# Two chained attention layers on eight cores: u's products cut into pieces among the opening's row tiles

## The chip, the cores and the metric

The kernel runs on the 8 cores of one Trainium2 chip, all with the same program and different data. The metric is the device time of the slowest core, in microseconds (us), as the median of several runs.

## What is computed

The input x has 4 images of 256 channels and 64 x 64 = 4096 positions. Layer 0 is a self-attention over positions with 32-channel queries and keys, layer 1 a second one with biases on the result of the first. Cut to what matters:

```python
q = einsum('dc,bcn->bdn', q_weight, x); k = einsum('dc,bcn->bdn', k_weight, x)   # d = 32
v = einsum('oc,bcn->bon', v_weight, x)
x1 = gamma0 * einsum('bcj,bij->bci', v, softmax(q.T k)) + x                      # layer 0
f, g, h = wf x1 + bf, wg x1 + bg, wh x1 + bh                                     # each 32 channels
x0 = einsum('bck,bqk->bcq', h, softmax(f.T g))
out = gamma1 * (wv x0 + bv) + x1                                                 # layer 1
```

Arithmetic is fp32. A product that must be exact is made from a high and a low part of its operand in the fast fp32r format ("hi" and "lo").

## The kernel before, in words

Two cores share an image. A core owns 2048 positions (4 blocks of QB = 512, units 0 to 3) and also works on the other core's 4 blocks (units 4 to 7) as far as layer 1 needs them: for these it does not need all 256 channels of x1, but only their products g and h with 64 channels. "u" is that shortcut: w_u = v_weight times (wg, wh), and u = w_u x has 64 channels for each of the 32 tiles of 128 positions. u_st keeps its hi and lo parts. The names are st, acc_own, mx and rest for four PSUM tensors of two banks each; acc and aux are the two halves of rest.

Every engine has its own hand-written instruction list, and semaphores tie them together. The stages are these.

**Opening.** x arrives in 8 blocks, own and other in turn (ARRIVAL). For block i: TensorE projects queries and keys into st (`project_qk`, L574). ScalarE copies the hi parts out (`stack_hi`, L887 to L891, two copies a block). GpSimd copies one third of the stacked operand (`copy_qk`, L491 or L495). VectorE makes the lo parts from st and hi (`stack_lo`, L1034 and L1038: one for an other block, two for an own one). Then come 4 row tiles (`row_tile`, L617): scores of 128 queries of unit 0 against the block's 512 keys. Each is followed by its maximum on VectorE (`rowmax`, L1065) and its sum of exponentials on ScalarE (`rowsum`, L904), after which its bank is free. Last come 4 pieces of u's product (`project_u`, L588, 64 columns wide), two blocks to a bank of acc_own; ScalarE and VectorE split the first two banks into hi and lo inside the opening (`split_u`), VectorE the other two behind it (`take_u`). From the 20th row tile on, TensorE runs each row tile twice (L608, the first result is overwritten).

**Handover.** VectorE joins the maxima of unit 0 (`maximum`), TensorE turns them (`turn_max`, L625) and ScalarE puts them into two extra rows of q_stack (`put_max`, L922).

**Main loop of layer 0**, over 276 tiles t. For each, TensorE computes the scores of 128 keys against 512 queries (`scores`, L645, 5 tiles ahead), ScalarE exponentiates them (e_t, L939), two engines make p_hi and p_lo, and TensorE adds them to the sums (`sums`, L665 to L667: six matmuls for an own unit). Who makes p_hi and p_lo is written by hand, one letter a tile, in the string SPLITS: a is ScalarE then GpSimd, b ScalarE then VectorE, c VectorE then GpSimd, d VectorE for both. Row tiles of the next units are spread over the tiles; those of unit 4 (L611) take two banks each and lie in tiles 0 to 12. GpSimd also splits the transposed x in 16 pieces (`split_xt`, L478 and L480), which sums needs two tiles at a time.

**Layer 1** follows with the same kinds of steps and is not touched.

## Time and profile before

| | |
|---|---|
| median of 3 runs | 620.19 us (618.86 to 620.3) |
| profiled execution, its own time | 621.27 us |
| span of its slowest core (core 3) | 619.3 us |
| spans of the other cores | 613.7 to 617.6 us |
| TensorE busy | 586.8 us (95%) |
| ScalarE, VectorE, GpSimd busy | 74%, 74%, 68% |

The profile is one execution. The span runs from the first to the last instruction of the slowest core; the time of the execution holds about 2 us around it. Busy time is time in which an engine executes something; the granted clock says which of TensorE's two speeds held (1.00 is 2.4 GHz, 0.50 is 1.2 GHz).

### The profile page before, as it was taken

To read this page: it belongs to the slowest core of one execution; us is meant where nothing else is said; L and a number is where in the kernel's file an instruction comes from. 1 tells how busy PE (TensorE), PEld (TensorE's weight loads), DVE (VectorE), ACT (ScalarE), POOL (GpSimd) and SP (SyncE) were. 2 spreads that over 40 slices of the span, in tenths; PEclk is the share of its full clock that TensorE was granted. 3 is DMA by queue.
4 is the path that set the end of the run, shared out by engine and by line. 5 is a ranking of instruction groups with operands and counts; after the bars stand their busy time and mean duration, and the time that the engine had idled before them with its cause. 6 is when DMAs were issued, how large, how long until landed. Compare 5 with 4: busy or idle time off the path is not lost.

```text
span 619.3 us, 7870 instructions; the slowest of 8 cores (613.7 to 619.3 us)
## 1 busy us (share of the span) xinstructions
PE 586.8 (95%) x2552; PEld 394.9 (64%) x2552; DVE 460.8 (74%) x765; ACT 459.1 (74%) x991; POOL 422.5 (68%) x344
## 2 busy tenths in 40 slices
PE   7998999999989999998999999899989999999896
PEld 3786777677757777776777777677746444444331
DVE  1887898978797797679879878478768786877433
ACT  2887889998879999889999878766656554445561
POOL 3178997983759677768888756655729645557693
PEclk9997999999999999999999999899998998999998
DMA  8920000000000000000000000000000000000001
GB/s 220 311 75 2 0 1 1 1 0 2 0 1 1 1 1 2 0 2 0 1 1 2 0 2 0 1 1 2 1 1 0 1 1 2 17 18 18 17 18 51
DMA packets 5031, 11.92 MB, mean 19 GB/s; under 512 B 800, under 2 KB 1152, under 8 KB 4480
## 3 DMA queue, kind: packets, MB, share of 16 engines
q1 hardware_dynamic: 4992, 11.44, 6.0%
q8 instruction: 20, 0.33, 0.2%
q14 instruction: 19, 0.16, 0.1%
HBM read 9.34 MB, written 2.10 MB: 18 GB/s over the span
## 4 chain that ended last, share of the span: by engine, by line
PE 74%; DVE 12%; ACT 6%; issue 4%; POOL 2%; DMA 2%; SPq 0%; POOLq 0%; ACTq 0%
PE mx L617 11%; PE acc_own L665 8%; PE st L645 8%; PE acc_own L666 7%; PE acc_own L667 7%; PE rest L762 6%; DVE negmax L1065 6%; PE rest L682 4%; PE rest L683 4%; PE st L737 2%; PE acc_own L737 2%; PE st L574 2%; PE acc_own L588 2%; ACT mx L904 2%; PE rest L691 2%
## 5 line engine op out<-in xcount | busy, mean ns | idle before, releaser
L543 POOL TENSOR_TENSOR p_lo<-e_t,p_hi 128x512 fp32r<-128x512 f32 x220 | 286.4, 1321 | 110.7 <-DVE p_hi L1100 80.2
L1065 DVE TENSOR_REDUCE negmax<-mx 128x1 f32<-128x512 f32 (+1 forms) x344 | 235.6, 699 | 96.1 <-PE mx L617 92.2
L939 ACT ACTIVATE e_t<-st 128x512 f32<-128x512 f32 x256 | 154.0, 603 | 30.6 <-PE st L645 29.9
L904 ACT ACTIVATE mx<-mx,negmax 128x512 f32<-128x512 f32 (+1 forms) x216 | 147.9, 685 | 38.1 <-DVE negmax L1065 36.6
L617 PE MATMUL mx<-k_stack,q_stack 96*128 96x512 f32 x336 | 137.2, 424 | 8.2 <-ACT mx L904 5.1
L552 POOL TENSOR_TENSOR s<-e 128x512 f32<-128x512 f32 x64 | 83.7, 1336 | 46.0 <-PE rest L768 45.8
L1100 DVE TENSOR_REDUCE p_hi<-e_t 128x512 fp32r<-128x512 f32 x160 | 108.1, 677 | 5.6 <-ACT e_t L939 5.2
L665 PE MATMUL acc_own<-p_hi,xt_hi 128*128 128x512 f32 x256 | 107.6, 420 | 1.1 <-DVE y L1123 1.0
L645 PE MATMUL st<-q_stack,k_stack 98*128 98x512 f32 x256 | 105.4, 414 | 2.2 <-ACT e_t L939 1.5
L666 PE MATMUL acc_own<-p_hi,xt_lo 128*128 128x512 f32 x256 | 101.5, 396 | 0.0
L667 PE MATMUL acc_own<-p_lo,xt_hi 128*128 128x512 f32 x256 | 101.2, 395 | 0.0
L617 PEld LDWEIGHTS mx<-k_stack,q_stack 96*128 96x128 f32 x336 | 62.9, 190 | 53.8 <-DVE negmax L1065 18.4
L944 ACT ACTIVATE p_hi<-e_t 128x512 fp32r<-128x512 f32 x95 | 60.7, 639 | 0.0
L645 PEld LDWEIGHTS st<-q_stack,k_stack 98*128 98x128 f32 x256 | 49.1, 192 | 17.9 <-ACT e_t L939 5.0
L665 PEld LDWEIGHTS acc_own<-p_hi,xt_hi 128*128 128x128 f32 x256 | 48.8, 191 | 15.2 <-POOL p_lo L543 4.1
L666 PEld LDWEIGHTS acc_own<-p_hi,xt_lo 128*128 128x128 f32 x256 | 49.1, 192 | 12.4 <-issue 2.2
L682 PE MATMUL rest<-p_hi,u_st 128*128 128x512 f32 x127 | 54.1, 426 | 2.2 <-POOL p_lo L543 1.6
L667 PEld LDWEIGHTS acc_own<-p_lo,xt_hi 128*128 128x128 f32 x256 | 48.3, 189 | 11.9
L965 ACT ACTIVATE e<-st 128x1024 f32<-128x1024 f32 x32 | 32.7, 1022 | 30.5 <-PE st L737 30.5
L683 PE MATMUL rest<-p_lo,u_st 128*128 128x512 f32 x127 | 50.4, 397 | 0.0
L965 ACT ACTIVATE e<-acc_own 128x1024 f32<-128x1024 f32 x32 | 32.7, 1023 | 18.9 <-PE acc_own L737 18.5
L768 PE MATMUL rest<-s,ones 128*32 128x512 f32 x90 | 46.2, 612 | 0.0
(137 smaller groups left out, 670.8 us busy)
## 6 DMA issues: line engine op xcount, KB each, us to landing
xt_raw<-in_xt SPq DMA_DIRECT2D x4, 1024.0 KB, 18.5
x_own<-in_x SPq DMA_DIRECT2D x4, 512.0 KB, 9.6
x_oth<-in_x SPq DMA_DIRECT2D x4, 512.0 KB, 11.1
out<-y SPq DMA_DIRECT2D x8, 256.0 KB, 2.4
w_vn_sb<-in_w_vn SPq DMA_DIRECT2D x1, 256.0 KB, 6.0
w_v_sb<-in_w_v SPq DMA_DIRECT2D x1, 256.0 KB, 17.7
w_all_sb<-in_w_all SPq DMA_DIRECT2D x1, 224.0 KB, 3.6
w_fgh_sb<-in_w_fgh SPq DMA_DIRECT2D x1, 96.0 KB, 9.5
```

Of the source, the lines that this page charges most:

```text
L543: eng.tensor_tensor(p_lo[:, t % RING, :], e_t[:, t % RING, :], p_hi[:, t % RING, :].bitcast(F32), ALU.subtract).then_inc(lo_ok["pool"], 1)
L552: eng.tensor_tensor(s2[:, w % SRING, :], e1[:, w % WRING, 0:QB], e1[:, w % WRING, QB:2 * QB], ALU.add)\
L617: eng.matmul(row_bank(k), qs[0:STACK, block_at * QB + s * P:block_at * QB + (s + 1) * P], keys[0:STACK, at(c)], start=True, stop=True).the ...
L645: eng.matmul(st[:, t % 2, :], ks[0:KROWS, j * P:(j + 1) * P], qs[0:KROWS, at(unit)], start=True, stop=True).then_inc(st_psum, 1)
L665: eng.matmul(acc_own[:, c, :], x_hi, hi, start=(j == 0), stop=False)
L666: eng.matmul(acc_own[:, c, :], x_lo, hi, start=False, stop=False)
L667: mm = eng.matmul(acc_own[:, c, :], x_hi, lo, start=False, stop=(j == KT - 1))
L682: eng.matmul(acc[:, 0, :], u_st[:, j, :], hi, start=(j == 0), stop=False)
L904: eng.activation(row_bank(k), row_bank(k), ACT.Exp, bias=negmax[:, kind, s, c:c + 1], accum_out=lpart[:, kind, s, c:c + 1]).then_inc(rowsu ...
L939: eng.activation(e_t[:, t % RING, :], st[:, t % 2, :], ACT.Exp).then_inc(exp_ok, 1)
L1065: eng.tensor_reduce(negmax[:, maxima_of(unit), s, c:c + 1], row_bank(k), AX.X if unit != NOWN else AX.XY, ALU.max, negate=True)\
L1100: return eng.tensor_reduce(out, in_, AX.X, ALU.max)
```

## The change

It rewrites the opening and the first tiles behind it.

- TensorE's opening follows the strings OPENING, one a block, a letter a step: r is a row tile, p a projection for the block after next, u the next piece of u's product. 26 of the 32 pieces lie in the strings, 3 come behind the last row tile, 1 behind `turn_max`, 2 behind the first two `scores` (U_BEHIND). The pieces are 96 columns wide where 64 hold data (WU; the other 32 are zeros and are overwritten by the next piece), but for the last of each bank.
- The first two row tiles of the kernel now stand ahead of the third projection. Row tiles rotate over three banks (ROW_BANKS); the fourth, acc, and both of acc_own hold u (`u_bank`). The doubled row tiles are gone.
- ScalarE makes one copy a block instead of two; GpSimd makes two instead of one, from it. VectorE's lo part of the block waits for GpSimd's copies. Both engines do the next block's parts in the middle of a block's row tiles (LO_AT).
- `split_u` comes later (behind blocks 5 to 7), `take_u(3)` behind the first tiles' splits. `turn_max(0)` writes to a bank of st. The unit-4 rows start in tile 1, and the first one on acc waits for all of u.
- Only 2 score tiles precede the loop, 3 stand in tile 0, two in tile 1 (RAMP), then one a tile. The first 64 letters of SPLITS are other ones.
- The first 1 MB of the transposed x is loaded ahead of the last three blocks of x, and GpSimd splits 5 of its pieces in the opening instead of 3; 5 instead of 6 are issued ahead of the loop.

```diff
-XT_FIRST = 6
+XT_FROM, XT_FIRST = (3, 5)
...
+WU = 3 * D
+ROW_BANKS = (0, 1, 3)
+OPENING = ('rrprur', 'ruurrpr', 'rpruruuruu', 'rrprr', 'ruurpruur', 'rrpruru', 'urruuurruuu', 'rrruuruuu')
+U_BEHIND = (3, 1, 99)
+U_HI, U_LO = ({5: 0, 6: 1}, {6: 0, 7: 1})
+RAMP = (5,)
+U_LAST = 0
+LO_AT, MX_FIRST, ROWS_FROM = (2, 1, 1)
...
-plan_maximum(NOWN, spread(by_pair(NOWN), [SLOT[0, j] for j in range(SKEW - 7)], ROWS_AT))
+plan_maximum(NOWN, spread(by_pair(NOWN), [SLOT[0, j] for j in range(ROWS_FROM, SKEW - 7)], ROWS_AT))
...
-        return (k % 4,)
+        return (ROW_BANKS[k % len(ROW_BANKS)],)
     if ROWS[k][0] == NOWN:
-        return (0, 1) if k % 2 == 0 else (2, 3)
+        return (0, 1) if k % 2 == 0 or k < FIRST_ROWS + MX_FIRST else (2, 3)
...
+FIRST_ON_ACC = next(k for k in range(len(ROWS)) if 2 in banks_of(k))
...
-SPLITS = ("acaccccccccccccccccccadaccccccccccccccacaccaccabccbbbdccbcacccac"
+SPLITS = ("dacaaacccbdcacacadcccacacaccacccccccccccaadadacabdacbcbbbcacccac"
...
+        def u_bank(m):
+            return acc[:, 0, :] if m in (0, 3) else acc_own[:, m - 1, :]
...
+        def max_bank(unit):
+            return st[:, 1, :] if unit == 0 else aux[:, 0, :]
...
-            for i in range(2, NBLK):
+            for i in range(2, 5):
                 load_x(ARRIVAL[i])
-            for i in range(3):
+            load_xt(0)
+            for i in range(5, NBLK):
+                load_x(ARRIVAL[i])
+            for i in range(1, 3):
                 load_xt(i)
...
+                eng.wait_ge(qk_hi, i + 1)
                 if n >= NOWN:
-                    eng.wait_ge(qk_hi, 2 * i + 1)
-                    eng.tensor_copy(ks[D:2 * D, cut], ks[0:D, cut].bitcast(F32)).then_inc(k_copied, 1)
-                    eng.wait_ge(k_copied, n - NOWN + 1)
+                    k = raw[STACK:P, at(n - NOWN)]
+                    eng.tensor_copy(ks[0:D, cut], k).then_inc(k_copied, 1)
+                    eng.tensor_copy(ks[D:2 * D, cut], k).then_inc(k_copied, 1)
+                    eng.wait_ge(k_copied, 2 * (n - NOWN + 1))
                 else:
-                    eng.wait_ge(qk_hi, 2 * i + 2)
-                    eng.tensor_copy(qs[2 * D:3 * D, cut], qs[0:D, cut].bitcast(F32)).then_inc(q_copied, 1)
-                    eng.wait_ge(q_copied, n + 1)
+                    q = ks[2 * D:3 * D, cut].bitcast(F32)
+                    eng.tensor_copy(qs[0:D, cut], q).then_inc(q_copied, 1)
+                    eng.tensor_copy(qs[2 * D:3 * D, cut], q).then_inc(q_copied, 1)
+                    eng.wait_ge(q_copied, 2 * (n + 1))
...
                 copy_qk(i)
-                if i >= NBLK - 3:
-                    split_xt(i - NBLK + 3)
-            eng.wait_ge(xt_ok, 3)
+                if i >= XT_FROM:
+                    split_xt(i - XT_FROM)
...
-                    eng.wait_ge(qk_hi, 2 * (i - 1))
...
-                    elif m >= 2:
-                        eng.wait_ge(u_ok, i - 2)
+                        eng.wait_ge(zeroed, ZEROED)
+                    elif m == 3:
+                        eng.wait_ge(u_ok, 2)
                 to = (i % 2 * SUB + s) * 2 * D
+                cols = min(WU, QB - to)
                 for k in range(CT):
-                    mm = eng.matmul(acc_own[:, m % 2, to:to + 2 * D], x_of(n)[:, k, s * P:(s + 1) * P],
-                                    w_u[:, k, :], start=(i % 2 == 0 and s == 0 and k == 0),
+                    mm = eng.matmul(u_bank(m)[:, to:to + cols], x_of(n)[:, k, s * P:(s + 1) * P],
+                                    w_u[:, k, 0:cols], start=(i % 2 == 0 and s == 0 and k == 0),
                                     stop=(i % 2 == 1 and s == SUB - 1 and k == CT - 1), skip_group_check=True)
                 if i % 2 == 1 and s == SUB - 1:
...
-                for _ in range(ROW_WARM if WARM_FROM <= k < FIRST_ROWS else 0):
-                    eng.matmul(row_bank(k), qs[0:STACK, 0:P], keys[0:STACK, at(c)], start=True, stop=True)
+                if k == FIRST_ON_ACC:
+                    eng.wait_ge(u_ok, NBLK)
...
                 for s in range(SUB):
-                    mm = eng.transpose(aux[0:KROWS, 0, s * P:(s + 1) * P], nm_cols[:, kind, s, :],
+                    mm = eng.transpose(max_bank(unit)[0:KROWS, s * P:(s + 1) * P], nm_cols[:, kind, s, :],
...
+            def more_u(count):
+                for i, s in pieces[:count]:
+                    project_u(i, s)
+                del pieces[:count]
...
-                    eng.wait_ge(q_copied, ARRIVAL[i] + 1)
+                    eng.wait_ge(q_copied, 2 * (ARRIVAL[i] + 1))
                 else:
-                    eng.wait_ge(k_copied, ARRIVAL[i] - NOWN + 1)
-                if i + 2 < NBLK:
-                    project_qk(i + 2)
-                for s in range(SUB):
-                    row_tile(k)
-                    k += 1
-                for s in range(SUB):
-                    project_u(i, s)
+                    eng.wait_ge(k_copied, 2 * (ARRIVAL[i] - NOWN + 1))
+                for step in OPENING[i]:
+                    if step == "p":
+                        project_qk(i + 2)
+                    elif step == "r":
+                        row_tile(k)
+                        k += 1
+                    else:
+                        more_u(1)
+            more_u(U_BEHIND[0])
             eng.wait_ge(ident_ok, 2)
-            eng.wait_ge(zeroed, ZEROED)
             eng.wait_ge(ks_ones, 1)
             turn_max(0)
-            for t in range(AHEAD):
+            more_u(U_BEHIND[1])
+            for t in range(2):
                 scores(t)
+            more_u(U_BEHIND[2])
...
+            scored = 2
             for t in range(NT):
-                if t + AHEAD < NT:
-                    scores(t + AHEAD)
-                else:
-                    scores1(t + AHEAD - NT)
+                while scored < (RAMP[t] if t < len(RAMP) else t + AHEAD + 1):
+                    if scored < NT:
+                        scores(scored)
+                    else:
+                        scores1(scored - NT)
...
-                    eng.activation(ks[0:2 * D, at(n)], st[0:2 * D, i % 2, :], ACT.Copy).then_inc(qk_hi, 1)
-                    eng.activation(qs[0:D, at(n)], st[2 * D:3 * D, i % 2, :], ACT.Copy).then_inc(qk_hi, 1)
+                    eng.activation(ks[0:STACK, at(n)], st[0:STACK, i % 2, :], ACT.Copy).then_inc(qk_hi, 1)
                 else:
-                    eng.activation(ks[0:D, at(n)], st[3 * D:4 * D, i % 2, :], ACT.Copy).then_inc(qk_hi, 1)
-                    eng.activation(raw[:, at(n - NOWN)], st[0:STACK, i % 2, :], ACT.Copy).then_inc(qk_hi, 1)
+                    eng.activation(raw[:, at(n - NOWN)], st[:, i % 2, :], ACT.Copy).then_inc(qk_hi, 1)
...
-                if i + 2 < NBLK:
-                    stack_hi(i + 2)
                 for s in range(SUB):
+                    if s == 2 and i + 2 < NBLK:
+                        stack_hi(i + 2)
                     rowsum(k)
                     k += 1
-                if i in (2, 4):
-                    split_u(i // 2 - 1)
+                if i in U_HI:
+                    split_u(U_HI[i])
...
-                eng.wait_ge(qk_hi, 2 * i + 1)
+                if n < NOWN:
+                    eng.wait_ge(qk_hi, i + 1)
+                    eng.tensor_tensor(qs[D:2 * D, cut], st[2 * D:3 * D, i % 2, :], ks[2 * D:3 * D, cut].bitcast(F32),
+                                      ALU.subtract).then_inc(qk_lo, 1)
+                    eng.wait_ge(q_copied, 2 * (n + 1))
+                    eng.wait_ge(qk_lo, lows(i) + 1)
+                else:
+                    eng.wait_ge(k_copied, 2 * (n - NOWN + 1))
                 eng.tensor_tensor(ks[2 * D:3 * D, cut], st[k_from:k_from + D, i % 2, :], ks[0:D, cut].bitcast(F32),
                                   ALU.subtract).then_inc(qk_lo, 1)
-                if n < NOWN:
-                    eng.wait_ge(qk_hi, 2 * i + 2)
-                    eng.tensor_tensor(qs[D:2 * D, cut], st[2 * D:3 * D, i % 2, :], qs[0:D, cut].bitcast(F32),
-                                      ALU.subtract).then_inc(qk_lo, 1)
...
-            stack_lo(1)
             k = 0
             for i in range(NBLK):
                 for s in range(SUB):
+                    if s == LO_AT and i + 1 < NBLK:
+                        stack_lo(i + 1)
                     rowmax(k)
                     k += 1
-                if i + 2 < NBLK:
-                    stack_lo(i + 2)
-                if i in (2, 4):
-                    split_u(i // 2 - 1)
+                if i in U_LO:
+                    split_u(U_LO[i])
             maximum(0)
             take_u(2)
-            take_u(3)
+            for t in range(SPLIT_AHEAD):
+                split(t)
             eng.wait_ge(w_in, 16 * W_LOADS)
             eng.tensor_scalar(gbo[:, :], b_o_sb[:, :], gam[:, 1:2], None, ALU.mult).then_inc(const_ok, 1)
             eng.wait_ge(const_ok, 2)
-            for t in range(AHEAD):
-                if t < SPLIT_AHEAD:
-                    split(t)
             for t in range(NT):
+                if t == U_LAST:
+                    take_u(3)
```

In TensorE's list the fifth opening block stood like this before (L574 projection, L617 row tile, L588 u):

```order
L574 MATMUL st<-x_own,w_all_sb 96x512 [waits qk_lo,x_in3,qk_hi,q_copied]
L574 MATMUL st<-x_own,w_all_sb 96x512
L617 MATMUL mx<-k_stack,q_stack 128x512 [waits rowsum_ok] x2
L617 MATMUL rest<-k_stack,q_stack 128x512 [waits rowsum_ok] x2
L588 MATMUL acc_own<-w_u,x_own 128x64 [waits u_ok]
L588 MATMUL acc_own<-w_u,x_own 128x64 x7
L574 MATMUL st<-x_oth,w_all_sb 128x512 [waits qk_lo,x_in7,qk_hi,k_copied]
L574 MATMUL st<-x_oth,w_all_sb 128x512
```

It was a projection, four row tiles, four pieces of u in one run, the next projection. Now (L593 projection, L638 row tile, L609 u), from the last three steps of the fourth block's 'rrprr' through the fifth block's 'ruurpruur':

```order
L593 MATMUL st<-x_oth,w_all_sb 128x512 [waits qk_lo,x_in6]
L593 MATMUL st<-x_oth,w_all_sb 128x512
L638 MATMUL rest<-k_stack,q_stack 128x512 [waits rowsum_ok]
L638 MATMUL mx<-k_stack,q_stack 128x512 [waits rowsum_ok]
L638 MATMUL mx<-k_stack,q_stack 128x512 [waits rowsum_ok,q_copied,qk_lo]
L609 MATMUL acc_own<-w_u,x_own 128x96 x4
L638 MATMUL rest<-k_stack,q_stack 128x512 [waits rowsum_ok]
L593 MATMUL st<-x_own,w_all_sb 96x512 [waits qk_lo,x_in3]
L593 MATMUL st<-x_own,w_all_sb 96x512
L638 MATMUL mx<-k_stack,q_stack 128x512 [waits rowsum_ok]
L609 MATMUL acc_own<-w_u,x_own 128x96 x4
L638 MATMUL mx<-k_stack,q_stack 128x512 [waits rowsum_ok]
```

The four pieces moved to between the row tiles, two and two, and each row tile waits for the sum three tiles back. At the end of the opening TensorE's list before held the last u's, the turned maxima (L625), and six scores with nothing between them:

```order
L617 MATMUL rest<-k_stack,q_stack 128x512
L588 MATMUL acc_own<-w_u,x_oth 128x64 x8
L625 MATMUL rest<-ident,nm_cols 98x128 [waits rowsum_ok,ks_ones,nm_step0,zeroed,ident_ok]
L625 MATMUL rest<-ident,nm_cols 98x128 x3
L645 MATMUL st<-q_stack,k_stack 128x512 [waits max_rows0]
L645 MATMUL st<-q_stack,k_stack 128x512
L645 MATMUL st<-q_stack,k_stack 128x512 [waits exp_ok] x3
L645 MATMUL st<-q_stack,k_stack 128x512 [waits exp_ok,w_in]
```

Now (L609 is u, L650 the turned maxima, L670 a score):

```order
L638 MATMUL mx<-k_stack,q_stack 128x512 [waits rowsum_ok]
L609 MATMUL acc_own<-w_u,x_oth 128x64 x2
L609 MATMUL rest<-w_u,x_own 128x96 [waits u_ok]
L609 MATMUL rest<-w_u,x_own 128x96 x7
L609 MATMUL rest<-w_u,x_oth 128x96 x2
L650 MATMUL st<-ident,nm_cols 98x128 [waits k_copied,qk_lo,nm_step0,ks_ones,ident_ok]
L650 MATMUL st<-ident,nm_cols 98x128 x3
L609 MATMUL rest<-w_u,x_oth 128x96 x2
L670 MATMUL st<-q_stack,k_stack 128x512 [waits max_rows0]
L670 MATMUL st<-q_stack,k_stack 128x512
L609 MATMUL rest<-w_u,x_oth 128x96 x2
L609 MATMUL rest<-w_u,x_oth 128x64 x2
```

Three pieces of u moved from ahead of the turned maxima to behind them, one at once and two behind the first two scores; the turned maxima went from rest to st. In GpSimd's list before, behind the sixth block's copy, pieces of the transposed x were split (L478, L480) between the copies of the seventh and eighth block (L495, L491):

```order
L478 CAST xt_hi<-xt_raw 128x512 [waits xt_in0,k_copied]
L480 TENSOR_TENSOR xt_lo<-xt_raw,xt_hi 128x512 [waits xt_hi_ok]
L495 CAST q_stack<-q_stack 32x512 [waits qk_hi,xt_ok]
L478 CAST xt_hi<-xt_raw 128x512 [waits xt_in0,q_copied]
L480 TENSOR_TENSOR xt_lo<-xt_raw,xt_hi 128x512 [waits xt_hi_ok]
L491 CAST k_stack<-k_stack 32x512 [waits qk_hi,xt_ok]
L478 CAST xt_hi<-xt_raw 128x512 [waits xt_in0,k_copied]
L480 TENSOR_TENSOR xt_lo<-xt_raw,xt_hi 128x512 [waits xt_hi_ok]
```

Now the copies of the fourth, fifth and sixth block (L509 and L510 of keys, L514 and L515 of queries) and the first two splits (L495, L497) look like this:

```order
L509 CAST k_stack<-raw 32x512 [waits qk_hi,q_copied]
L510 CAST k_stack<-raw 32x512
L495 CAST xt_hi<-xt_raw 128x512 [waits xt_in0,k_copied]
L497 TENSOR_TENSOR xt_lo<-xt_raw,xt_hi 128x512 [waits xt_hi_ok]
L514 CAST q_stack<-k_stack 32x512 [waits qk_hi,xt_ok]
L515 CAST q_stack<-k_stack 32x512
L495 CAST xt_hi<-xt_raw 128x512 [waits xt_in0,q_copied]
L497 TENSOR_TENSOR xt_lo<-xt_raw,xt_hi 128x512 [waits xt_hi_ok]
L509 CAST k_stack<-raw 32x512 [waits qk_hi,xt_ok]
L510 CAST k_stack<-raw 32x512
```

The split of the transposed x now stands behind the fourth block's copies, so the fifth block's copies are behind its wait for xt_in0.

## Rows read from the trace of the kernel before

**Rows 1.** The page's head, its busy times and its clock by slices.
```profile
span 619.3 us, 7870 instructions; the slowest of 8 cores (613.7 to 619.3 us)
...
PE 586.8 (95%) x2552; PEld 394.9 (64%) x2552; DVE 460.8 (74%) x765; ACT 459.1 (74%) x991; POOL 422.5 (68%) x344
...
PEclk9997999999999999999999999899998998999998
```
**Rows 2.** Busy time of each engine in stretches; count in brackets, then TensorE's clock.
```profile
core 3: us, PE busy (x) PEld busy (x) DVE busy (x) ACT busy (x) POOL busy (x), PEclk, DMA share, GB/s
15.20:48.70 33.50, 33.47 (x194) 26.30 (x192) 27.89 (x48) 29.96 (x79) 16.03 (x21) 1.00 0.56 182
48.70:50.90 2.20, 0.85 (x5) 0.62 (x6) 2.06 (x8) 1.01 (x3) 2.12 (x3) 0.96 0.00 0
50.90:57.40 6.50, 6.03 (x13) 3.66 (x14) 3.86 (x7) 4.40 (x9) 5.10 (x5) 0.50 0.01 3
57.40:75.00 17.60, 17.17 (x74) 13.59 (x73) 15.08 (x17) 14.37 (x29) 17.28 (x17) 1.00 0.00 0
57.70:150.00 92.30, 89.30 (x375) 67.18 (x374) 78.33 (x122) 83.37 (x196) 78.66 (x66) 1.00 0.00 1
```
**Rows 3.** The chain that ended last: start, duration, what.
```profile
...
14.02 1.75 PE st L574 x4
15.77 0.47 PE mx L617 x2
...
45.34 0.24 PE mx L617
45.61 0.70 DVE negmax L1065
46.33 1.45 ACT mx L904 x4
47.78 1.35 ACT rest L904 x4
49.13 0.24 issue
49.38 0.63 PE rest L625 x4
50.03 0.60 ACT q_stack L922
50.67 0.79 PE st L645
51.48 1.08 ACT e_t L939 x2
...
55.83 0.43 PE acc_own L665
...
60.62 0.24 PE st L645
```
**Rows 4.** Groups by line and shape to 56 us: busy, mean ns, idle before.
```profile
...
L904 ACT ACTIVATE mx<-mx,negmax 128x512 f32<-128x512 f32 x16 | 10.5, 656 | 1.7 <-DVE negmax L1065 1.7
...
L904 ACT ACTIVATION_READ_ACCUMULATOR mx<-mx,negmax 128x1 f32 x16 | 3.1, 196 | 0.0
...
L574 PE MATMUL st<-x_oth,w_all_sb 128*128 128x512 f32 x16 | 7.8, 609 | 1.5 <-DMA x_oth<-in_x 1.5
...
L588 PE MATMUL acc_own<-w_u,x_oth 128*128 128x64 f32 x64 | 7.6, 271 | 0.0
...
L1034 DVE TENSOR_TENSOR k_stack<-st,k_stack 32x512 fp32r<-32x512 f32 x8 | 5.5, 688 | 10.8 <-ACT k_stack L887 8.6 <-ACT k_stack L890 2.0
...
L1100 DVE TENSOR_REDUCE p_hi<-e_t 128x512 fp32r<-128x512 f32 x2 | 1.4, 686 | 1.2 <-ACT e_t L939 1.2
...
L891 ACT ACTIVATE raw<-st 96x512 f32<-96x512 f32 x4 | 2.4, 594 | 0.1
...
L495 POOL CAST q_stack<-q_stack 32x512 fp32r<-32x512 f32 x4 | 2.4, 606 | 15.3 <-ACT q_stack L888 15.3
```
**Rows 5.** VectorE in order of time: start, duration, instruction.
```profile
...
24.88 1.29 DVE L1065 TENSOR_REDUCE negmax<-mx 128x1 f32<-128x512 f32 x2 [1.20 <-PE mx L617]
26.08 1.28 DVE L1065 TENSOR_REDUCE negmax<-rest 128x1 f32<-128x512 f32 x2
27.39 0.68 DVE L1034 TENSOR_TENSOR k_stack<-st,k_stack 32x512 fp32r<-32x512 f32 x1
28.11 0.69 DVE L1038 TENSOR_TENSOR q_stack<-st,q_stack 32x512 fp32r<-32x512 f32 x1
...
38.07 0.76 DVE L1046 TENSOR_TENSOR u_st<-acc_own,u_st 128x256 fp32r<-128x256 f32 x2 [0.45 <-ACT u_st L897]
...
48.13 0.19 DVE L1076 TENSOR_REDUCE nm_parts<-negmax 128x4 f32<-128x32 f32 x1
```
**Rows 6.** What touches xt_raw: duration min/median/max in ns, starts, landing.
```profile
...
L478 POOL CAST xt_hi<-xt_raw x8: 607/609/614, 30.6 to 55.6; 128x512 fp32r<-128x512 f32 x8
L480 POOL TENSOR_TENSOR xt_lo<-xt_raw,xt_hi x8: 1262/1268/1287, 31.3 to 56.3; 128x512 fp32r<-128x512 f32 x8
L446 SPq DMA_DIRECT2D xt_raw<-in_xt x4: 550/738/1502, 10.8 to 17.2; - x4
...
DMA to landing us min/median/max: 15.8/18.5/20.5
```
**Rows 7.** The two engines that make p_lo, over the whole span.
```profile
...
L543 POOL TENSOR_TENSOR p_lo<-e_t,p_hi x220: 1260/1292/1794, 53.2 to 477.7; 128x512 fp32r<-128x512 f32 x110
...
L1109 DVE TENSOR_TENSOR p_lo<-e_t,p_hi x35: 681/692/1582, 101.8 to 464.1; 128x512 fp32r<-128x512 f32 x35
```
**Rows 8.** TensorE in order of time: the last u's and the turned maxima.
```profile
...
46.78 1.90 PE L588 MATMUL acc_own<-w_u,x_oth 128*128 128x64 f32 x16
49.38 0.62 PE L625 MATMUL rest<-ident,nm_cols 128*98 128x128 f32 x4 [0.70 <-ACT rest L904]
```

39 lines of the change are left out of this document (24 added, 15 removed).

## The prediction, made before the run

> **What bounds the kernel now.** I read the page's head first [rows 1]: TensorE is busy for 586.8 of 619.3 us, no other engine for more than 74%, and the granted clock is full or nearly so in every slice but the fourth (46 to 62 us), which has a 7. The change touches only the opening and the tiles behind it, so I cut this into stretches [rows 2]. From 15.2 to 48.7 us TensorE is busy for 33.47 of 33.50 us; ScalarE (29.96) and VectorE (27.89) have spare time. From 48.7 to 50.9 it is busy for 0.85 of 2.20 us: the handover. From 50.9 to 57.4 the granted clock is 0.50 (1.2 GHz). From 57.7 to 150 us it is busy for 89.30 of 92.30 us, so it binds there too, and whatever it reaches earlier shifts the rest. The chain of waits says the same [rows 3]: TensorE from 14.02 on, then the last maxima and four sums of exponentials (45.61 to 49.13), the turned maxima at 49.38, their copy at 50.03, the first score at 50.67, its exponential at 51.48, the first sums at 55.83, the end of tile 1 at 60.62. I measure the gain at that end of tile 1.
>
> **Prices.** A projection is 1.75 us and a row tile 0.235 [rows 3]. A piece of u is four records, spaced (1.90 - 0.271) / 15 = 0.109 us [rows 8, 4], so 0.434. A maximum is 0.60 (two start 1.20 apart), a lo part 0.72, a pair of u halves 0.76 [rows 5]. Four sums of exponentials run from 46.33 to 49.13 with a last read of 0.1 over, so 0.67 each [rows 3]; a copy of ScalarE takes 0.59, and the next starts 0.62 behind it [rows 4]. A row tile's maximum starts 0.27 behind it, its exponential 0.72 behind that [rows 3], and the bank is free some 0.84 later (0.656 and 0.196 for the read [rows 4]).
>
> **1. The opening.** Removed: 12 doubled row tiles (2.8 us), 3 of the 32 pieces from ahead of the turned maxima (1.3), and one copy a block on ScalarE. TensorE's list from the first row tile to the turned maxima is now 6 projections (10.5), 32 row tiles (7.5) and 29 pieces (12.6): 30.6 us. It starts at 14.02, where the third projection stood, as the first row tiles need only block 0, ready by 12.5 (GpSimd's copies from 10.5, two of 0.61, then VectorE's 0.72). So 44.6 us is the least for TensorE. The least for VectorE, from 14.3: 32 maxima (19.2), 10 lo parts (7.2), two splits of u (1.5), the joining (0.7; it starts at 48.13 and TensorE could go on at 48.9): 42.9. The least for ScalarE, from 15.0: 32 x 0.67 + 6 x 0.62 + 1.4 = 26.5, so 41.5. Three engines now stand within 3 us of each other, so waits between them count.
>
> I walked the strings once, giving each row tile the latest of TensorE's place, its bank (the tile three before) and the block's lo parts. The blocks' first row tiles come out at 14.0, 17.1, 21.0, 25.8, 29.0, 33.6, 37.9 and 42.0, the last row tile at 43.8, and TensorE's waits add up to 2.0 us, none longer than 0.4. The three-bank ring costs 0.27 + 0.72 + 0.84 = 1.83 us for three tiles, under ScalarE's 3 x 0.67, so ScalarE's rate sets it and not the ring. The turned maxima start at 46.6 against 49.38: 2.8 us earlier. VectorE is done with the joining by 46.1.
>
> **2. The width.** No row shows 96 columns. From below: 64 columns take 0.109 us [rows 8], while 512 take 0.44 (1.75 / 4), 0.86 ns a column; 96 columns stream in 0.083, less than what 64 already take, so the floor is something else than the columns. The turned maxima, four of 128 columns in one pass, are spaced (0.62 - 0.277) / 3, some 0.11. From above: in proportion, 0.163, which on 28 wide pieces is 28 x 4 x 0.054 = 6.0 us. I take 0.109, by the row of 128 columns.
>
> **3. The handover.** From the turned maxima to the first score 1.29 us as before (49.38 to 50.67): 47.9, with a piece of u beneath. Score to exponential was 0.81 at the low clock; at 2.4 GHz I take the 0.3 of row tile to maximum: 48.2, done at 48.75. Letter d gives tile 0 to VectorE alone: 0.69 and 0.69 [rows 4, 7], so the first sums start at 50.3. Before, tile 0 took ScalarE after two exponentials and GpSimd's 1.29, with five scores and a row pair ahead. Two pieces of u (0.87) lie between the scores while TensorE would wait for exponentials. Turned maxima to sums: 3.7 us against 6.45. Then, at full clock: six matmuls (1.4), two scores (0.5), pair, three matmuls, pair, three matmuls (2.35): 54.5, plus the third row pair that before had by 60.62 (0.47): 55.0. That is 5.6 us earlier; it holds the half clock that before had on its matmuls (0.43 for 0.235 [rows 3]). take_u(3) moves to behind the first splits: VectorE does it from about 51.1 to 52.7, and the second row pair, the first on acc, comes at 53.3, so that wait is empty; if VectorE came 1 us later it would cost 0.4.
>
> **4. GpSimd and the load.** The fifth block's copies now stand behind a split that waits for the first MB of the transposed x. Before, it was issued at 10.8 and these loads landed 15.8 to 20.5 us after issue [rows 6], so at 26.6 to 31.3. Now three blocks (1.57 MB) fewer are ahead of it; at 0.31 MB a us, which the stretch gives (182 GB/s over 33.5 us is 6.1 MB, in 0.56 x 33.5 = 18.8 busy us, 0.32), that is 5 us less: 21.5 to 26.2. Two copies, split (0.61 + 1.27), two copies again fit if it lands by 24.1: in my walk the fifth block's copies start at 25.3 and have 0.7 to spare. So the price is 0 to 2.1 us; I take 0.5. The three blocks of x that come later have 3 us or more of margin (their projections start at 26, 30 and 34).
>
> **5. SPLITS.** Of the first 20 tiles, 16 instead of 20 use GpSimd for p_lo, 8 instead of 2 use ScalarE for p_hi. GpSimd was busy for 17.28 of 17.60 us there and TensorE for 17.17 [rows 2]: TensorE had 0.4 us to win. I count it at nothing: ScalarE takes six more copies (3.2 us over 45 us, of which it has 10 spare by its 83.37 of 92.30).
>
> Here the trace and a rule differ in size. p_lo on VectorE has a median of 0.692 us but a longest of 1.582 [rows 7]. The Trainium skill, SBUF — State Buffer, section "SBUF: two separate sides", says that a VectorE instruction with two SBUF inputs and a GpSimd one that reads SBUF exclude each other for the whole instruction. By the median the four instructions cost VectorE 2.8 us in 20 tiles; by the rule up to 6.3.
>
> **Sum.** 5.6 - 0.5 = 5.1 us earlier. Against the profiled execution's own 621.27 us (span 619.3 and 2.0 around it) this is 616.2; that execution lies 1.1 above the median, and 620.19 - 5.1 = **615.1 us**.
>
> **The rivals.**
> - *More than that (0.14).* The 3.0 us that TensorE idles between 57.7 and 150 [rows 2] fall by half or whole, as GpSimd and VectorE are unloaded: 612.1 to 613.6. For it: GpSimd at 98%. Against: in that stretch TensorE had little to win.
> - *The clock falls all the same (0.14).* Before, it fell at 50.9 behind 2.2 us with 0.85 busy. Now TensorE is busy for 3.1 of the 3.7 us from 46.6 to 50.3, but those are small matmuls. If it fell at 48.9 for the same 6.5 us, the dense 5.1 us behind 50.3 would do half the work: 2.6 lost, 617.7.
> - *The block's own chain (0.07).* Hi copy, two GpSimd copies, then the lo parts in the middle of the maxima: if each of 7 blocks comes 0.4 us later than in my walk, 2.8 lost, 617.9. For it: three engines within 3 us. Against: the copies are made one block ahead.
> - *VectorE blocked by GpSimd (0.06).* Four instructions of 1.58 instead of 0.69 us cost 3.6 us, 2.5 of which VectorE has spare (15.08 of 17.60): 1.1 lost, 616.2. The skill's rule above says that this is how a long one comes about; the trace's 0.770 us mean beside the 0.69 median would agree with few such meetings.
> - *The columns count (0.03).* 6.0 us on TensorE: 621.1, no change that can be told. It takes 0.155 us a record to eat the gain.
> - *Slower (0.04).* The first MB of the transposed x lands no earlier than before at its latest. Everything behind block 4 shifts by landing less 24.1. At 29.7 us the gain is gone; slower by 2 us needs 31.7, just past the latest that the rows give (31.3): 622. It is one late transfer in a queue, and GpSimd's list makes all of the opening wait for it.
>
> **Chances and range.** Forecast 0.52, its own range 614.0 to 616.2 (the load's price 0 to 1.5). Below 612.4 lies 0.05 (the first rival's end), above 618.0 lie the last two (0.07) and about 0.08 of the clock's and the chain's: **612.4 to 618.0** leaves out 2 in 10. A difference below 0.3% (1.9 us) can't be told from none: faster 0.88, same 0.08, slower 0.04.
>
> **What would show it.** Right: TensorE's turned maxima at 46 to 47.5 us on a core like this one; u records spaced 0.109; the clock row without the dip at 50 us; first sums by 51; the stretch behind tile 1 as long as before. Wrong, by step: 1, gaps ahead of row tiles with VectorE's lo part or ScalarE as releaser, over 3 us in sum; 2, u records spaced 0.12 or more; 3, a clock of 0.50 around 49 to 56, or VectorE still in take_u when row pair two is due; 4, GpSimd idle on a DMA ahead of its first split and VectorE's lo part for block 4 later than 28.8; 5, TensorE idle on p_lo in the first 20 tiles.

## The result, and the profile after

The changed kernel takes 618.01 us in the median (615.68 to 619.73), the kernel before on the same chip 620.22 (618.75 to 620.54): a ratio of 0.9962, interval 0.9948 to 0.9977. That is 2.2 us or 0.4% faster, where 5.1 us were forecast; 618.01 lies just above the range. In a few executions of several kernels the cores of one die had a lower clock throughout and took some per cent longer; they are left out everywhere.

The time is that of the slowest core, so I also use two steadier measures. The **mean core span** is the mean over the 8 cores and over all timed executions: before 615.5, changed 613.7, each with a standard error of 0.1 to 0.15 us. The kernel before has 615.5 to 615.6 on three of the chips used and 615.9 on the fourth, where e5, e8, e9 and e10 ran, so 0.3 of what these four add to it is the chip's. The **start of a given instruction** is averaged over the 8 cores of the profiled execution. Two profiles of the changed kernel agree in it to 0.03 us, but the first row tile starts anywhere from 12.57 to 13.16 us in kernels that leave everything ahead of it alone, as x lands earlier or later. A difference of up to 0.3 us between two starts can be that; where it matters I count from the turned maxima on.

The page's head and clock row of the changed kernel, for [rows 1]:
```profile
span 617.4 us, 7855 instructions; the slowest of 8 cores (612.1 to 617.4 us)
...
PE 585.5 (95%) x2540; PEld 391.5 (63%) x2540; DVE 460.4 (75%) x761; ACT 459.2 (74%) x993; POOL 423.4 (69%) x347
...
PEclk9999999999999999999999999999998998999998
```
TensorE is busy for 1.3 us less on its slowest core, and the clock row has lost its 7 in the fourth slice. The stretches of core 2, in the columns of [rows 2]:
```profile
core 2: us, PE busy (x) PEld busy (x) DVE busy (x) ACT busy (x) POOL busy (x), PEclk, DMA share, GB/s
13.52:47.58 34.06, 32.83 (x174) 23.31 (x174) 30.09 (x52) 27.46 (x75) 22.18 (x29) 1.00 0.61 194
47.58:51.60 4.02, 3.39 (x22) 2.65 (x21) 2.66 (x6) 2.69 (x5) 0.00 (x0) 1.00 0.02 4
51.60:57.40 5.80, 5.59 (x24) 3.98 (x23) 5.37 (x8) 5.15 (x11) 5.53 (x5) 1.00 0.00 0
57.70:150.00 92.30, 88.81 (x371) 66.11 (x370) 76.36 (x120) 86.44 (x203) 75.83 (x63) 1.00 0.00 1
```
The opening now lasts from 13.52 to 47.58 us, with TensorE busy for 32.83 of 34.06. Its clock is 1.00 up to and beyond 57.4 us, where before had 0.50 for 6.5 us. Behind 57.7 us it is busy for 88.81 of 92.30 us, 0.5 less than before, so it waits more there. The chain of waits on the same core, for [rows 3]:
```profile
13.52 0.52 PE mx L638 x2
...
25.55 0.30 PE mx L638
...
25.88 1.30 DVE negmax L1106 x2
...
27.22 0.70 DVE q_stack L1073
...
28.01 0.68 DVE k_stack L1079
...
28.72 0.70 DVE negmax L1106
...
29.45 0.79 ACT rest L941 x2
...
30.28 0.50 PE rest L638
...
45.31 2.26 PE rest L609 x20
47.58 0.45 PE st L650 x4
...
48.05 0.60 ACT q_stack L959
...
48.69 0.51 PE st L670
...
49.23 0.61 ACT e_t L976
...
49.86 0.70 DVE p_hi L1141
...
50.58 0.68 DVE p_lo L1150
...
51.82 1.29 DVE gbo L1265
...
54.95 0.70 PE rest L632 x2
```
Three things are to be seen. In the middle of a block (25.55 to 30.28) the readers of a row tile need two maxima, two lo parts, a maximum and an exponential until its bank is free; TensorE has other work for nearly all of that time and idles for 0.17 us at its end. From the turned maxima to tile 0's p_lo (47.58 to 50.58) each link follows the last within 0.04 us. And gbo, a product of 128x2 numbers, takes 1.29 us and stands ahead of the last part of u, for which the second row pair (54.95) waits.

Who TensorE waited for from 13.52 to 47.58 us (total, times, longest):
```profile
PE mx L638 <- ACT mx L941: 0.7, 3, 0.3
PE rest L638 <- ACT rest L941: 0.2, 1, 0.2
```
With the shorter waits there are seven: six (1.1 us idle) end with ScalarE's read of the row tile three before, one (0.1 us) with a lo part.

### The profile page after: what moved, and what is told of

It reads as the page before. It is cut to its first block, busy times and chain, and to the rows that moved or that the text cites. A ratio compares the mean times of both kernels' runs of the same rounds, so it can differ in the third digit from the quotient of the medians.

```text
span 617.4 us, 7855 instructions; the slowest of 8 cores (612.1 to 617.4 us)
## 1 busy us (share of the span) xinstructions
PE 585.5 (95%) x2540; PEld 391.5 (63%) x2540; DVE 460.4 (75%) x761; ACT 459.2 (74%) x993; POOL 423.4 (69%) x347
## 4 chain that ended last, share of the span: by engine, by line
PE 73%; DVE 14%; ACT 6%; issue 4%; DMA 1%; SPq 0%; ACTq 0%; DVEq 0%
PE mx L638 12%; PE acc_own L690 8%; PE acc_own L691 7%; PE st L670 7%; PE acc_own L692 7%; PE rest L788 7%; DVE negmax L1106 7%; PE rest L708 4%; PE rest L709 4%; PE st L763 3%; PE acc_own L763 2%; ACT mx L941 2%; DVE p_hi L1141 2%; PE rest L717 2%; ACT e_t L976 1%
## 5 line engine op out<-in xcount | busy, mean ns | idle before, releaser
L563 POOL TENSOR_TENSOR p_lo<-e_t,p_hi 128x512 fp32r<-128x512 f32 x215 | 280.8, 1325 | 116.3 <-DVE p_hi L1141 76.0
L1106 DVE TENSOR_REDUCE negmax<-mx 128x1 f32<-128x512 f32 (+1 forms) x350 | 240.2, 699 | 96.9 <-PE mx L638 92.3
L941 ACT ACTIVATE mx<-mx,negmax 128x512 f32<-128x512 f32 (+1 forms) x222 | 151.8, 684 | 34.6 <-DVE negmax L1106 33.0
L638 PE MATMUL mx<-k_stack,q_stack 96*128 96x512 f32 x342 | 142.1, 431 | 9.2 <-ACT mx L941 6.1
L1141 DVE TENSOR_REDUCE p_hi<-e_t 128x512 fp32r<-128x512 f32 x150 | 101.5, 677 | 5.7 <-ACT e_t L976 5.3
L670 PE MATMUL st<-q_stack,k_stack 98*128 98x512 f32 x256 | 103.3, 406 | 1.6 <-ACT e_t L976 1.4
L638 PEld LDWEIGHTS mx<-k_stack,q_stack 96*128 96x128 f32 x342 | 64.5, 192 | 57.3 <-ACT mx L941 20.4
L981 ACT ACTIVATE p_hi<-e_t 128x512 fp32r<-128x512 f32 x105 | 67.0, 638 | 0.0
L670 PEld LDWEIGHTS st<-q_stack,k_stack 98*128 98x128 f32 x256 | 48.4, 189 | 15.9 <-ACT e_t L976 4.0
```

Source lines behind the costliest of these rows:

```text
L563: eng.tensor_tensor(p_lo[:, t % RING, :], e_t[:, t % RING, :], p_hi[:, t % RING, :].bitcast(F32), ALU.subtract).then_inc(lo_ok["pool"], 1)
L638: eng.matmul(row_bank(k), qs[0:STACK, block_at * QB + s * P:block_at * QB + (s + 1) * P], keys[0:STACK, at(c)], start=True, stop=True).the ...
L670: eng.matmul(st[:, t % 2, :], ks[0:KROWS, j * P:(j + 1) * P], qs[0:KROWS, at(unit)], start=True, stop=True).then_inc(st_psum, 1)
L941: eng.activation(row_bank(k), row_bank(k), ACT.Exp, bias=negmax[:, kind, s, c:c + 1], accum_out=lpart[:, kind, s, c:c + 1]).then_inc(rowsu ...
L1106: eng.tensor_reduce(negmax[:, maxima_of(unit), s, c:c + 1], row_bank(k), AX.X if unit != NOWN else AX.XY, ALU.max, negate=True)\
L1141: return eng.tensor_reduce(out, in_, AX.X, ALU.max)
```

## The experiments

Each kernel below differs from the changed one by the lines shown, except for two that start from the kernel before. The starts (us) are means over the 8 cores of the profiled execution; "exp n" is exponential n, counted from 0. One exponential belongs to each tile t. The ratio is to the kernel before on the same chip.

| kernel | turned maxima | first sums | exp 7 | exp 20 | exp 128 | mean core span | ratio, 95% interval |
|---|---|---|---|---|---|---|---|
| before | 48.55 | 54.59 | 61.61 | 92.99 | 271.25 | 615.5 | |
| changed | 46.91 | 51.07 | 57.70 | 90.56 | 269.14 | 613.7 | 0.9962 [0.9948, 0.9977] |
| changed again (e16) | 46.93 | 51.09 | 57.72 | 90.58 | 269.17 | 613.7 | 0.9959 [0.9944, 0.9974] |
| e1 old letters | 47.03 | 51.85 | 58.96 | 91.95 | 270.14 | 614.6 | 0.9975 [0.9961, 0.9989] |
| e2 64 columns | 46.63 | 50.79 | 57.55 | 90.36 | 268.94 | 613.6 | 0.9966 [0.9951, 0.9980] |
| e3 old order | 62.25 | 67.52 | 75.10 | 108.08 | 286.65 | 631.2 | 1.0242 [1.0215, 1.0269] |
| e4 before, rows not doubled | 49.45 | 56.16 | 63.34 | 94.72 | 272.95 | 616.8 | 1.0037 [1.0017, 1.0057] |
| e5 all of u ahead | 48.47 | 52.60 | 59.73 | 92.45 | 271.06 | 615.5 | 0.9988 [0.9971, 1.0006] |
| e6 gbo late | 46.95 | 51.11 | 57.14 | 90.47 | 270.49 | 614.8 | 0.9978 [0.9963, 0.9992] |
| e7 delay | 49.33 | 53.49 | 60.13 | 92.99 | 271.57 | 615.7 | 1.0002 [0.9985, 1.0020] |
| e8 pairs from tile 0 | 47.14 | 51.77 | 62.53 | 94.34 | 272.85 | 617.2 | 1.0025 [1.0006, 1.0043] |
| e9 four banks | 50.73 | 58.20 | 66.77 | 99.19 | 277.79 | 620.4 | 1.0097 [1.0065, 1.0129] |
| e10 lo parts earlier | 49.28 | 53.44 | 60.08 | 92.95 | 271.56 | 616.0 | 1.0012 [0.9989, 1.0034] |
| e11 lo parts later | 52.63 | 56.79 | 63.43 | 96.28 | 274.86 | 619.7 | 1.0080 [1.0056, 1.0105] |
| e12 before, new letters | 48.26 | 54.44 | 62.22 | 93.53 | 272.04 | 616.3 | 1.0019 [1.0004, 1.0033] |
| e13 mixed letters | 46.93 | 51.08 | 57.72 | 90.57 | 268.68 | 613.0 | 0.9953 [0.9935, 0.9970] |
| e14 lo part of q left out | 46.35 | 50.51 | 57.14 | 90.01 | 268.60 | 612.6 | 0.9934 [0.9915, 0.9954] |
| e15 projection first | 49.50 | 53.66 | 60.29 | 93.16 | 271.73 | 616.0 | 0.9994 [0.9982, 1.0007] |

My theories after the result: the opening gained less than walked because of its waits; the rest went to the handover, to tiles 7 to 20 (32.9 us against 31.4 in before, exponential 7 to 20) and to low clocks late in the span. The first rival was that the new letters cost what is missing; the second, that an early gain is given back by itself.

### Is an early gain kept? (e7)

```diff
+                for _ in range(10 if k == FIRST_ROWS - 1 else 0):
+                    eng.matmul(row_bank(k), qs[0:STACK, 0:P], keys[0:STACK, at(c)], start=True, stop=True)
```


> The changed kernel with the last row tile of the opening computed ten more times ahead of itself (2.35 us of TensorE's work at full clock, so that everything behind starts as late as before the change). Theory (what is reached earlier at the first sums is kept to the end, each later loss being of its own cause): the end of the span moves by 2.3 to 2.4 us, on the mean of the cores from 614.1 to 616.5. Rival (part of the gain is given back at places tied to time from the start and not to the work, the low clock near 388 us in 6 of 8 cores and in 1 of 8 before): the end moves by 1.3 to 1.6 us only, and the low clock near 388 us is in few cores, as before the change.

The turned maxima are 2.42 us later, exponential 128 2.43. The profiled execution's end is 1.47 later, which looked like the rival; over all timed executions the mean core span moves by 2.0 (613.7 to 615.7, standard error 0.2). So an early microsecond is worth about 0.85 at the end, with 0.7 to 1.0 as its 95% interval: most of it is kept, and whether the rival has a part is not shown.

### The low clock near 388 us (e16)

> The changed kernel once more, unchanged. Theory (the low clock near 388 us falls by chance in each core, more often than before the change, and costs 1.2 us where it falls): mean core span within 0.3 of 613.65 and 1.7 to 2.1 below the kernel before; in this profile some other number of cores than six has it. Rival (it is tied to the change and in most cores each time): again six or more of eight cores.

In the changed kernel's first profile the granted clock falls to 0.50 at 387 to 389 us in six of eight cores; in before's at 392 us in one. Core 0 and core 3 of that execution, TensorE alone:
```profile
core 0: us, PE busy (x), PEclk, DMA share, GB/s
384.00:388.60 4.60, 3.03 (x15) 1.00 0.00 0
388.60:392.00 3.40, 3.40 (x9) 0.52 0.02 5
```
```profile
core 3: us, PE busy (x), PEclk, DMA share, GB/s
384.00:388.60 4.60, 2.96 (x15) 1.00 0.00 0
388.60:392.00 3.40, 3.40 (x15) 1.00 0.02 5
```
The stretch ahead is the same on both, busy for 3.0 of 4.6 us. One core is then granted 1.2 GHz and does 9 matmuls where the other does 15; exponentials 200 to 206 take 8.96 us against 7.53. In e16 two of eight cores have it, in e13 two, in e7 three. The theory holds: the same kernel has it in six cores and in two, so one execution's count says little. It is not independent of the change, though: the three kernels with the old opening (before, e4, e12) have it in 1 of 24 cores, the changed one's two executions in 8 of 16. Why stays open. What it makes at the end can be estimated from the granted clocks of all timed executions. A core spends 14.9 us at 1.2 GHz before the change, of which the profile has 6.0 near 50 us, and 7.9 us after it, so behind 100 us there is no more of it than before (7.9 against about 8.9).

### The letters (e1, e12, e13)

```diff
-SPLITS = ("dacaaacccbdcacacadcccacacaccacccccccccccaadadacabdacbcbbbcacccac"
+SPLITS = ("acaccccccccccccccccccadaccccccccccccccacaccaccabccbbbdccbcacccac"   (e1; e12 the other way, on the kernel before)
+SPLITS = ("dacaaacccbdcacacadcccacaccccccccccccccacaccaccabccbbbdccbcacccac"   (e13)
```


> The changed kernel with the first 64 letters of SPLITS as they were. Theory 1 (the new letters cost VectorE p_lo beside GpSimd and ScalarE p_hi, and that is why tiles 8 to 20 take 32.9 us instead of 31.4 on the mean of the cores): the stretch from exponential 7 to exponential 20 shrinks by 0.7 to 1.1 us, and the time is 0.5 to 1 us below the changed kernel. Rival (the letters pay at the handover, where tile 0's split on VectorE replaces ScalarE behind its exponentials and GpSimd, and cost nothing later): first sums come about 0.8 us later, tiles 8 to 20 stay at 32.9, the time is 0.5 to 1 us above it.

> The kernel before with the new letters of the first 64 tiles and nothing else. In the changed kernel the new letters brought 1.26 us at exponential 7 and 1.0 at exponential 128. Theory (that is a property of the letters: tile 0 by VectorE alone, less for GpSimd in tiles 0 to 8): first sums about 0.8 us earlier than 54.59, exponential 128 about 1.0 earlier, mean core span 0.7 to 1.2 below the kernel before. Rival (the letters fit only the changed opening, where VectorE has its first splits ahead of take_u(3)): with two take_u ahead of the splits tile 0 waits for VectorE, first sums come up to 2 us later, and the time is the same or above.

> The changed kernel with the new letters for tiles 0 to 22 and the old ones from 23 on. With the new letters the lead over the old ones is 1.40 us at exponential 25 and 1.00 at exponential 128. Theory (the lead is made ahead of tile 23, and the new letters between 26 and 43 lose 0.4): exponential 128 0.3 to 0.5 us earlier than in the changed kernel, mean core span 0.3 to 0.5 below. Rival (where old and new letters meet, an engine has both queues' work, and what was gained is lost): the same within 0.2 or above.

e1: the rival holds. The letters bring 0.78 at the first sums and 1.26 at exponential 7, and exponential 7 to 20 takes 33.0 us without them as well, so theory 1 falls. Their lead is 1.40 at exponential 25 and 1.00 at 128. Not all of that is the letters' own. In e1 the turned maxima are 0.12 later, and in two of eight cores the clock falls at 52 us, which costs these 0.8 us by exponential 7 and 0.8 more by 20. In the other six the letters are worth 0.7 at the first sums, 0.95 at exponential 7 and 0.5 at 128, counted from the turned maxima. e12: in the kernel before, the first sums come 0.15 earlier, but the first row tile 0.30 earlier, so the letters gain nothing there; they lose 0.6 by exponential 7 (0.2 of it by a low clock of 6.8 us in all cores, where before had 3.4 in two of them) and make it 0.8 slower. So they fit only the changed handover, the rival again. e13: the lead lost between 26 and 43 comes back, exponential 128 is 0.46 earlier, as expected. Mean core span 613.0 +-0.3 against 613.7 +-0.2 is not enough to call it faster than the changed kernel; against the kernel before it is (0.9953).

### The row pairs of unit 4 (e8)

```diff
-LO_AT, MX_FIRST, ROWS_FROM = (2, 1, 1)
+LO_AT, MX_FIRST, ROWS_FROM = (2, 1, 0)
```


> The changed kernel with the row pairs of unit 4 spread from tile 0 on, as before the change (ROWS_FROM 0), so that three tiles instead of four have two pairs and one of these is tile 0. Theory (a deferred pair is not worth TensorE's 0.47 us but 1.19, since a tile with two pairs takes 3.29 us against 2.10 while VectorE and ScalarE read both, and the forecast counted 0.47): exponential 7 to 20 takes 31.4 us again instead of 32.9, exponential 7 comes at most 0.7 later, and the mean core span falls by 0.5 to 0.9 us from the changed kernel's 613.65. Rival (what is saved at the later tile is paid in tile 0, where the pair waits for take_u's bank and holds the first sums): exponential 7 comes 1.2 to 1.5 later and the end is the same within 0.3.

Both were half right. Exponential 7 to 20 takes 31.8 us instead of 32.9, a mean that holds three cores with a low clock in that stretch; the five others take 31.3, as the kernel before does (31.4). So the pairs are what makes these tiles longer, by all of the 1.5 us. In the changed kernel's TensorE, in order of time, the second pair of a tile is seen to wait:
```profile
60.84 0.64 PE L632 MATMUL mx<-k_stack,q_stack 96*128 96x512 f32 x2
...
62.62 0.74 PE L632 MATMUL rest<-k_stack,q_stack 96*128 96x512 f32 x2 [0.44 <-ACT rest L941]
```
VectorE needs 1.23 for a pair's maximum, then ScalarE reads; the pair at 62.62 is held until then, 1.78 us behind the one before. But spread from tile 0 it costs 4.8 us by exponential 7, more than either expected, and 3.8 us even in the two cores whose clock stays full. On core 4 of e8, TensorE in order of time and a stretch:
```profile
55.07 1.19 PE L632 MATMUL rest<-k_stack,q_stack 96*128 96x512 f32 x2 [2.07 <-DVE u_st L1100]
```
```profile
core 4: us, PE busy (x) PEld busy (x) DVE busy (x) ACT busy (x) POOL busy (x), PEclk, DMA share, GB/s
...
54.00:61.00 7.00, 5.33 (x12) 3.78 (x13) 3.25 (x5) 2.99 (x5) 6.62 (x6) 0.51 0.00 0
```
The second pair stands in tile 0 and needs the bank of u's last part, which VectorE takes behind gbo: TensorE stands still for 2.07 us up to 55.07. From 54 to 61 us the granted clock is 0.51; it falls there in six of eight cores, for 3.4 to 10.2 us.

### gbo (e6)

The line and its waits are moved from ahead of take_u(3) into the loop:
```diff
+                if t == 30:
+                    eng.wait_ge(w_in, 16 * W_LOADS)
+                    eng.tensor_scalar(gbo[:, :], b_o_sb[:, :], gam[:, 1:2], None, ALU.mult).then_inc(const_ok, 1)
+                    eng.wait_ge(const_ok, 2)
```


> The changed kernel with VectorE's small product gbo (128x2), which took 1.28 us in the changed kernel beside GpSimd's p_lo and 0.22 us before, moved from ahead of take_u(3) to tile 30, with its wait for the late weights. Theory (it is on the path: gbo, take_u(3), second row pair): take_u(3) ends 1 us earlier or more, exponential 7 comes 0.2 to 0.8 us earlier than 57.70, and the mean core span falls by that. Rival 1 (VectorE or TensorE have other work to wait for there): nothing within 0.2. Rival 2 (take_u's first copy meets GpSimd's p_lo in its place and is the long one): take_u(3) starts 1.3 us earlier and ends less than 0.5 us earlier.

Exponential 7 comes 0.56 earlier, as the theory has it, but 0.38 of that is lost at the next tile. At tile 30 gbo takes 1.05 to 1.09 us in seven cores and costs them 1.1, since VectorE is on the path there. In core 3 it lies beside two of GpSimd's p_lo in a row, takes 2.32 and costs 3.6, with the clock at 0.50 from 120.7 us. The mean is 1.4. Core 4 of e6, in the chain:
```profile
118.14 1.09 DVE gbo L1269
```
So it was worth 0.1 to 0.2 where it stood, and the new place was the worse one.

### The order, the banks and the lo parts (e3, e9, e10, e11, e14, e15)

```diff
+OPENING = ('prrrruuuu',) * 6 + ('rrrruuuu',) * 2        (e3, with U_BEHIND = (0, 0, 0))
+ROW_BANKS = (0, 1, 2, 3)                                (e9, with u_bank(m) = acc_own[:, m % 2, :])
+LO_AT, MX_FIRST, ROWS_FROM = (1, 1, 1)                  (e10)
+LO_AT, MX_FIRST, ROWS_FROM = (3, 1, 1)                  (e11)
+few = cut if i == 0 else slice(cut.start, cut.start + 2)   (e14: columns of q's lo part)
+OPENING = ('prrrur', ...                                (e15)
```


> The changed kernel with the old order in the opening: a projection, four row tiles, four pieces of u, and no piece of u behind the turned maxima; banks, width, copies and letters stay as changed. Theory (the order in pieces is what lets TensorE work while VectorE and ScalarE read the row tiles; four row tiles on three banks in a row wait for them): turned maxima 3 to 5 us later than in the changed kernel (46.9 on the mean of the cores), time 3 to 5 us above it, so above the kernel before. Rival (the opening is bound by TensorE's sum of work, and its order is worth only the three pieces moved behind): 1.3 us later, and the clock, without pieces of u in the handover, may fall at 50 us, which costs another 2.6.

It is 15.3 us later at the turned maxima, three times the theory's figure. Core 4, one block and a run of four pieces of u behind 50 us:
```profile
19.68 0.25 PE mx L638
...
19.95 0.70 DVE negmax L1106
...
20.68 0.79 ACT mx L941 x2
...
21.51 0.50 PE mx L638
...
25.49 0.25 PE rest L638
...
51.62 3.73 PE rest L609 x16
```
The fourth row tile (21.51) needs the first one's bank, and the ring of three takes 1.83 us. A block takes 5.8 us (19.68 to 25.49) where its work is 4.4 (a projection 1.75, four row tiles 0.94, four pieces of u 1.74). The old order needed four banks (with them, in the kernel before, a block takes 4.4 us); the new one makes three nearly enough. Two more things are in the 15.3 us, and neither theory had the first: from 50 us the granted clock is 0.50 in all eight cores, for 10 to 20 us, so that the last two runs of pieces take 3.73 and 3.31 us instead of 1.73; and TensorE waits 1.6 us for the bank of u, which VectorE splits late.

> The changed kernel with the opening's row tiles on four banks again, and u on the two accumulator banks as before the change; order in pieces, width, copies as changed. Theory 1 (the ring of three banks, 1.82 us from a row tile to the next on its bank, is one of the things on which the opening waits): turned maxima 0.5 to 1.5 us earlier than 46.9 on the mean of the cores. Theory 2, the forecast's (the readers' rate and VectorE's lo parts set it, not the ring): turned maxima within 0.3 of 46.9. In both the first sums now wait for the last part of u, which is taken behind the first splits: 1.5 to 3 us later there, so the time as a whole is 0.5 to 2.5 us above the changed kernel's.

From the first maximum to that of the sixth block takes 20.1 us against 20.65 in the changed kernel (medians of the cores), so a fourth bank wins some 0.5 us by then, between the two theories' figures. Behind that u's pieces wait for their two banks: turned maxima 3.8 us later, a clock fall near 40 us in six cores, first sums 7.1 later. Both theories missed this; u's third bank is needed.

> The changed kernel with VectorE's lo parts of the next block ahead of the second row tile's maximum instead of the third's (LO_AT 1). Theory (the opening's waits are the chain maximum, lo parts, maximum, sum of exponentials, next row tile, of which every link is serial wherever the lo parts stand): turned maxima within 0.4 us of 46.9 on the mean of the cores. Rival (the place decides, since TensorE has its pieces of u only at some places of the string): 0.5 us or more later or earlier, and the time with it.

> The changed kernel with VectorE's lo parts of the next block behind the third row tile's maximum (LO_AT 3), where the one place earlier (LO_AT 1) brought the turned maxima from 46.9 to 49.3 us on the mean of the cores. Theory (the lo parts hold up the maxima whose banks TensorE needs next, so the later in the block they stand the better, until the next block's first row tile waits for them): turned maxima 0.3 to 1.5 us earlier, mean core span down by as much from 613.65. Rival (the chosen place is where both waits balance; one later makes each block's first row tile wait): turned maxima 0.5 to 2.5 us later, as on the other side.

2.4 us later with the lo parts one maximum earlier, 5.7 with one later. Both rivals hold in direction, e11's not in size (it said 2.5 at most): the place chosen is better than either side. From the first row tile to the turned maxima e10 takes 2.1 us longer than the changed kernel, and e11 4.7 in the four cores that keep their clock, so 0.3 and 0.7 us a block; the four others lose the clock near 32 us and 1.6 to 3.2 us more.

> The changed kernel with the lo part of q computed for 2 instead of 512 columns in own blocks 1 to 3 (the rest is zero; part of the computation is left out), so that VectorE is spared three times about 0.6 us in the middle of blocks' maxima. Theory (the chain maximum, lo part of q, lo part of k, maximum, sum of exponentials, next row tile holds TensorE, and it is what the forecast's walk took too short): turned maxima 1 to 1.8 us earlier than 46.9 on the mean of the cores. Rival (TensorE waits for something else as well, ScalarE's rate or the ring of three banks, which takes the place at once): less than 0.5 us earlier.

0.56 us earlier, just above the rival's half and far from the theory's 1 to 1.8. Three lo parts are cut from 0.69 to 0.16 us on VectorE (1.6 us in sum) and the ring takes their place, as core 4's chain shows:
```profile
28.12 0.25 PE rest L639
...
28.39 0.70 DVE negmax L1108
...
29.12 0.79 ACT rest L942 x2
...
29.95 0.51 PE rest L639
```
From row tile to row tile on one bank 1.83 us, on and on. That two limits lie close together would explain why neither e9 nor e14 alone moves much; no run takes both away.

> The changed kernel with the third projection ahead of the first row tiles, as before the change (the first string is prrrur for rrprur). Theory (the opening takes 34.1 us from the first row tile in both kernels, so the earlier first row tile, 12.83 against 14.38, is all of the gain at the turned maxima): turned maxima 1.3 to 1.7 us later than 46.9, as late as in the kernel before, the mean core span up by as much. Rival (later blocks' waits take it up, since TensorE is ahead of its readers there): turned maxima at most 0.5 us later.

2.6 us later, more than expected and more than the whole gain at the turned maxima (1.64). Core 0:
```profile
13.13 1.93 PE st L593 x4
...
15.33 0.70 DVE negmax L1106
```
The projection takes TensorE first, the readers of row tiles start at 15.70 instead of 13.35 us on the mean of the cores, and that is never caught up. 0.7 us of it lies ahead of the projection, which starts at 13.51 where the first row tile had started at 12.83.

### Covers of the clock, and the width (e2, e4, e5)

```diff
+WU = 2 * D                          (e2)
+U_BEHIND = (99, 0, 0)               (e5)
+WARM_FROM, ROW_WARM = 20, 0         (e4, on the kernel before)
```


> The changed kernel with u's pieces 64 columns wide, as before (WU = 2 * D). Forecast's step 2 (the width costs nothing): records of u spaced 0.109 us in both, turned maxima within 0.2 us of 46.9. On what the width is for, two theories. A (the columns count for the granted clock): with 64 columns the clock falls to 0.50 in or behind the opening in more than half of the cores, 2 us or more at exponential 20. B (the clock holds since TensorE has no long wait; the width is nothing): no low clock ahead of 380 us, mean core span within 0.4 of 613.65.

A group of u in e2, in the columns of [rows 4]:
```profile
L609 PE MATMUL acc_own<-w_u,x_own 128*128 128x64 f32 x32 | 4.1, 270 | 0.0
```
A record of 64 columns takes 270 ns in the mean, as in [rows 4], and the opening from the first row tile to the turned maxima takes 34.06 us against 34.08; the first row tile itself comes 0.26 us earlier. The clock falls near 50 us in one core of eight: theory B for the time.

> The kernel before without its 12 doubled row tiles (2.8 us of TensorE's work), nothing else. Theory A (they are pure work on the path): turned maxima 2.8 us earlier than 48.55 on the mean of the cores, and the time 2 to 2.8 us less, about what the whole change brought. Theory B (they lie in waits for VectorE, since its old order has four row tiles side by side): turned maxima 0.5 us earlier at most, the time within 0.5. Under both the granted clock says whether their activity held it: it may fall earlier than at 50 us, and each us at 0.50 costs 0.5.

Slower, which neither had: core 4 of e4, from 14 us:
```profile
core 4: us, PE busy (x) PEld busy (x) DVE busy (x) ACT busy (x) POOL busy (x), PEclk, DMA share, GB/s
14.00:41.70 27.70, 27.25 (x147) 19.84 (x146) 22.98 (x38) 24.77 (x64) 10.23 (x14) 1.00 0.71 230
41.70:48.50 6.80, 6.80 (x29) 6.32 (x28) 4.42 (x9) 4.58 (x13) 6.43 (x8) 0.50 0.01 1
```
With 2.8 us of work taken out TensorE comes to the turned maxima 0.9 us later. The granted clock falls at 41 to 43 us in seven of eight cores, where the doubled tiles stood. So they kept the clock. How far they lay in waits is seen on core 1, the one core whose clock stays full up to the turned maxima: from the last projection on it takes 12.68 us against 13.44 in the kernel before, so 0.8 of the 2.8 us are gained and 2.0 lay in waits. That is nearer to theory B (0.5 at most) than to A; the seven others lose more than these 0.8 by the clock.

> The changed kernel with all of u's pieces ahead of the turned maxima, so that TensorE has nothing beneath the handover (3 pieces, 1.3 us, are moved back). Theory (those pieces fill time in which TensorE waits for the copy and the first exponential; ahead of the turned maxima TensorE is the last to arrive): turned maxima 1.3 us later, first sums 0.9 to 1.3 later, the clock does not fall; the time 0.9 to 1.3 us above the changed kernel. Rival 1 (at the end of the opening VectorE's joining is last and the pieces fit ahead of it): no change within 0.3. Rival 2 (without pieces beneath, TensorE is idle for most of 3 us and the granted clock falls to 0.50 near 50 us as before the change): 2.5 us or more above.

Turned maxima and first sums are 1.5 us later, 0.24 of it because the first row tile is; the mean core span is 1.8 longer, 0.3 of it the chip's. In five of eight cores the clock falls at 52 us, and these take 11.6 us from the turned maxima to exponential 7, the three others 10.7. The theory holds for the sum, and rival 2 for part of it: without pieces of u beneath it the handover loses the clock in some cores.

## Why the prediction was wrong

It missed in its sizes. Forecast 5.6 us less 0.5; of the 5.6, 1.9 (+-0.2) were measured at the end, on the mean of the cores.

**Step 1, the opening, missed by 1.2 us, in the term of TensorE's waits.** Turned maxima came 1.64 us earlier, not 2.8. In the kernel before, TensorE's list takes 35.5 us from the third projection to the turned maxima; the walk gave 32.6 to what now stands there, 30.6 of work and 2.0 of waits, and it takes 34.08. So 3.5 us lie over the work, not 2.0. The profile marks 1.23 us as idle (32.83 busy of 34.06 on core 2); the seven waits set the next record back by 2.6 us in all, as the first record behind a wait is long (0.50 at 30.28 for 0.25), and the rest is spread over small amounts. Against the walk the opening is 0.4 us late at the fifth block, 1.0 at the eighth and 1.5 at the turned maxima. Of the 4.1 us of work taken from TensorE's list 1.4 were gained, as e4 gained 0.8 of 2.8; the other 0.2 is an earlier start. The length from the first row tile on is the same as before (34.08 and 34.17) only because the third projection (1.75) now lies in it.

The walk took the ring of banks at a flat 1.83 us, and the lo parts as something that only the block's own row tiles wait for. In the chain at 25.55 to 30.28 they stand between two maxima and so hold up a bank: the ring becomes longer by both (1.4 us). That is near the rival "the block's own chain", to which I gave 0.07, but not the same: it had the next block come late, and only one wait of seven ends with a lo part. What gives in its place when one link is shortened is the plain ring (e14). The sign that I had named, gaps of over 3 us in sum, did not show, for the idle time alone is 1.2.

**Step 2, the width, costs nothing, as forecast.** Twenty records in 2.26 us (45.31) are 0.113 apart, and e2 shows the same time with 64 columns.

**Step 3, the handover, missed by 0.9 us, and the pair behind it by 1.1.** Turned maxima to first sums: 4.16 us, not 3.7. The score starts 1.28 behind as forecast, but the exponential 0.53 behind it, not 0.3, and the sums another 0.3 behind p_lo. Before's own handover is 6.04 on the mean of the cores; I took 6.45, and 0.4 of the forecast was only that: half is the slowest core (6.25), half a misreading, since 55.83 is a row of the chain and that core's first sums start at 55.63. The clock held, as forecast. How much of the gain it makes no run separates. From the turned maxima to exponential 7 the changed kernel takes 10.8 us; before, the two cores with 3.4 us of low clock take 12.5 and the six with 6.8 take 13.3 (mean 13.1). In e5 a fall of 3.4 us costs 0.9. From these, 1 to 2 of the 2.3 us are the clock's, as an estimate. At the end of tile 1, where I measured the forecast, the lead is 4.1 us (59.75 and 55.68 on the mean), where 6.1 was walked ahead of the third row pair. The third row pair was counted at TensorE's 0.47 us. It makes a fourth tile of two pairs; by the exponentials' spacing a tile with one takes 2.10 us, one with two 3.29. The pair costs 1.19, and the lead shrinks from 3.9 to 2.4 us between exponentials 12 and 20; e8 shows the pairs' place to be the cause. I priced a moved instruction by its engine and not by its readers.

**Step 4, the load, cost nothing** where 0.5 was counted. GpSimd's first split, for [rows 6]:
```profile
21.93 0.61 POOL L510 CAST k_stack<-raw 32x512 fp32r<-32x512 f32 x1
22.60 0.61 POOL L495 CAST xt_hi<-xt_raw 128x512 fp32r<-128x512 f32 x1
```
It stands right behind the copy, with no wait for the transfer, and so it does in all eight cores.

**Step 5, the letters,** were counted at nothing behind tile 0. They bring another 0.3 us by exponential 7 in the cores of e1 that keep their clock (0.5 on the mean) and lose 0.4 to 0.5 between 26 and 43 (e1, e13).

**The sum,** on the mean of the cores: 5.5 forecast at the first sums, less 1.2 (opening), 0.4 and 0.5 (handover), is 3.4, measured 3.5. From there it is 3.9 at exponential 7, where before still has its low clock, and 2.4 at 20 for the pair; that is 1.1 less, where the forecast had 0.1 more. Less 0.3, which the letters make, is 2.1 at exponential 128; less 0.2 late is 1.9. The last is not settled. It is within the standard error, and low clocks need not be its cause, as over all executions there are no more of them late in the span than before.

**The rule on the shared side.** VectorE and GpSimd in the changed kernel, core 2:
```profile
51.82 1.28 DVE L1265 TENSOR_SCALAR gbo<-b_o_sb,gam 128x2 f32<-128x2 f32 x1
```
```profile
51.79 1.29 POOL L563 TENSOR_TENSOR p_lo<-e_t,p_hi 128x512 fp32r<-128x512 f32 x1 [6.42 <-ACT p_hi L981]
```
gbo starts 0.03 us behind GpSimd's p_lo and ends with it: 1.28 us against 0.22 in the kernel before, where GpSimd did not run beside it. It is so in all eight cores of both kernels (1.27 to 1.28, and 0.22). The Trainium skill, SBUF — State Buffer, section "SBUF: two separate sides", says that GpSimd and a VectorE instruction in a mode with two ports, or one with two SBUF inputs while GpSimd reads SBUF, shut one another out for the whole instruction. gbo reads and writes SBUF alone; by that rule, the trace agrees. It is the mechanism to which I gave 0.06, and which I looked for in p_lo alone. The same is seen in p_lo on VectorE (1.09 for 0.69), which cost nothing measurable up to exponential 20 (e1).

## What to carry to other kernels

Price a moved or deferred instruction by the slowest engine that reads its result in its new place, not by the engine that issues it. Work taken out of an engine that waits for others brings only a part of itself (1.4 of 4.1 us here, 0.8 of 2.8 in e4) unless the chain through the other engines gets shorter, and it may have kept the clock; test with a delay or with one link removed before believing a sum. Measure leads on the mean of all cores: one core, or one execution's late clock falls, can mislead by half a microsecond or more.

## What was not expected of the hardware

The same schedule is repeated to 0.03 us from one execution to another (exponential 128 at 269.14 and 269.17 us on the mean, and 10.8 us from the turned maxima to exponential 7 in all sixteen cores), while the granted clock falls at 388 us in two or in six of eight cores behind the same 3.0 busy of 4.6 us. And a fall of the clock can follow from less work: e4, which only takes work out, lost it at 41 to 43 us in seven cores, on core 4 behind 6.7 us with 6.25 busy (35.0 to 41.7). And gbo's 128x2 numbers took 0.22, 1.05 to 1.09, 1.28 or 2.32 us, as GpSimd's p_lo lay beside them.
